# Moving VectorE's additions, row moments and a sigmoid within the slots of an attention stage (one core)

## The chip, the cores and the metric

The kernel runs on one core of one Trainium2 chip. The metric is the device time of one execution in microseconds (us). Engines are named as the profile does: PE is TensorE, PEld its weight loads, DVE is VectorE, ACT is ScalarE, POOL is GpSimd, SP is SyncE. Each engine runs its own list of instructions in the order in which it is written; semaphores join the lists.

## The reference

A block of feed-forward, attention, feed-forward on x of 16 sequences x 256 rows x 128 columns, all float32:

```python
x = x + 0.5 * ffn(layernorm(x))      # ffn: 64 experts, each row goes to 8 of them, and a shared expert
x = x + attn(layernorm(x))           # 16 heads of 64, causal softmax over 256 rows
x = x + 0.5 * ffn(layernorm(x))      # the same ffn weights

scores = sigmoid(x @ gate_w.T)       # the router: 64 scores a row
# bias is added; the best 4 of 8 groups by the sum of their two best; the 8 best experts in these;
# weights are their scores, divided by their sum, times 2.5
y = sum_e w[e] * (silu(x @ Wg[e]) * (x @ Wu[e])) @ Wd[e]
```

## The kernel before

Everything is written by hand for each engine: a function `slot` for each of them, and loops that call it. There are three stages. `ffn_first` does the first feed-forward: four chunks of 512 rows through all experts ("dense"), and four chunks whose rows are sorted by expert, written to a buffer in device memory, computed in tiles ("sparse") and gathered again. `attention` does the middle part, and `ffn_second` the last one, dense and sparse chunks again.

The change is in `attention`. It runs over 64 steps: step k does four heads (quad k % 4) of sequence k // 4. An engine's `slot(k)` works at several steps at once. In slot k TensorE projects q, k and v of step k, applies the output weights of step k-2, transposes the probabilities of step k-1 and computes the scores of step k in two halves (pair 0, pair 1), and last multiplies the probabilities of step k-1 with its values. ScalarE computes the exponentials of step k-1, copies q, k, the transposed probabilities and v out of PSUM, and in some slots a router's exponential. VectorE's slot k holds, in this order:

- `copy_o(k-2)` (L1468), the copy of the attention output out of a bank that TensorE needs back for `project_v(k)` (L1183). TensorE waits there for `oT_done`.
- `normalise(k-1)` for both pairs (L1454, L1459);
- `front_apply` and `ln_apply` (L1418, L976), a layernorm's scaling, in some slots;
- `add`, three additions of gathered rows of the first feed-forward to x (L535), in slots 4 to 46;
- `ln_moments` (L964 to L969) in slots with k % 4 == 3, and `front_moments` (L1406 to L1411) in ten slots;
- `maxima` of pair 0 (L1476 to L1480), which waits for TensorE's scores of this very slot, pair 0; ScalarE's exponentials wait for it;
- `update_x` (L1487) in slots with k % 4 == 1;
- `routing(k)`: the sigmoid's end (`front_sigmoid`, L1424 and L1427), and up to four steps of the routing of the second feed-forward (L288 and on); in the late slots the plan and the places of the rows;
- `maxima` of pair 1, then `xT_low` (L982) in slots with k % 4 == 1.

The router of the second feed-forward is worked into these slots as "fronts". A front starts at slot s (`FRONTS`: 0, 4, 8, ... 32, and 37): its moments in slot s+6, its scaling and transposition in slot s+8, its logits on TensorE in slot s+9, at the end of the slot, after the scores of pair 1 (`front_logits`, L1120), its exponential on ScalarE in slot s+9 too, near the end (`front_exp`, L1309). VectorE's `front_sigmoid` is in slot s+10. Routing of a sparse chunk takes slots 14 to 19, the next 22 to 27, and so on.

```python
def front_sigmoid(b_):
    dve.wait_ge(c_exp, b_ + 1)
    V.tensor_scalar(front_score(b_), front_score(b_), 1.0, None, ALU.add).then_inc(c_plus, 1)
    dve.wait_ge(c_plus, b_ + 1)
    done = (c_half, second.score_done)[b_ % 2]
    V.reciprocal(front_score(b_), front_score(b_)).then_inc(done, 1)
```

GpSimd issues the gathers and, from slot 49, the scatters of rows (L481) for the second feed-forward; it waits for VectorE's moments in its own slots.

Of the kernel before, what the change touches and what calls it, by code (L numbers as in the profile page):

```python
# [20 lines left out]
TOPK = 8  # L21
# [985 lines left out]
GATHER_STEP, ADD_LAG = 3, 4  # L1007


def attention(nc, w, x_all, banks, psum, rows, b, mix_rows, y_rows, first, second, gathered, added):  # L1010
# [7 lines left out]
    chunk_of = [q.chunk for q in FIRST if q.sparse >= 0]  # L1018
# [8 lines left out]
    with ExitStack() as ctx:  # L1027
# [33 lines left out]
        def at(c, k):  # L1061
            return k, k // QUADS

        def moments_row(k):
            if k == 0:
                return 1
            return k // QUADS + 2 if k % QUADS == 3 and k // QUADS + 2 < NB else None

        def front_score(b_):
            half = b_ * TB % CT  # L1070
            scores = second.d.score[:, :] if b_ >= SPARSE * PER_CHUNK else b.score_k[:, b_ // PER_CHUNK, :]
            return scores[:, half * E:(half + TB) * E]

        def front_xn(b_, j):
            xn = second.d.xn[:, :, :] if b_ >= SPARSE * PER_CHUNK else b.xk[:, b_ // PER_CHUNK]
            return xn[:, b_ * TB % CT + j, :]
# [5 lines left out]
        def front_row(k, offset):  # L1082

            return FRONTS.index(k - offset) if k - offset in FRONTS else None

        def row_tiles(b):
            return slice(b * TB, (b + 1) * TB) if isinstance(b, int) else bass.ds(b * TB, TB)

        def lists_of(k):
            return range(max(GATHER_STEP * k, 0), min(max(GATHER_STEP * (k + 1), 0), SPARSE * CT * TOPK))  # L1090

        def run(engine, engine_slot):
            for k in range(STEPS + LEAD_A):
                engine_slot(0, k, True)
# [299 lines left out]
        @block.vector  # L1394
        def _(dve):
            ln_moments, ln_apply, xT_low = rows.on_vector(dve, acc)
            _, _, clear_run, route, plan, place, _ = second.on_vector(dve, k_bank)
            add = comb.on_vector(dve)
            V = nc.vector

            def front_moments(b_):
                x = x_all[:, row_tiles(b_), :]
                if b_ >= 1:
                    dve.wait_ge(c_rstd, 2 * b_)
                for j in range(TB):
                    i = V.bn_stats(b.stats[:, j, :], x[:, j, :])  # L1406
                i.then_inc(c_ln, 1)
                dve.wait_ge(c_ln, LN_STEPS * b_ + 1)
                V.memset(b.hold[:, 4:5], 0.0)
                for j in range(TB):  # L1410
                    i = V.bn_aggr(b.moments[:, j, :], b.stats[:, j, :])  # L1411
                i.then_inc(c_ln, 1)

            def front_apply(b_):
                x = x_all[:, row_tiles(b_), :]
                dve.wait_ge(c_rstd, 2 * b_ + 2)
                for j in range(TB):
                    i = V.tensor_scalar(front_xn(b_, j), x[:, j, :],  # L1418
                                        b.moments[:, j, 0:1], b.rstd[:, j:j + 1], ALU.subtract, ALU.mult)
                i.then_inc(c_ln, 1)  # L1420
# [7 lines that stand above are left out]

            def routing(k):

                if front_row(k, 10) is not None:
                    front_sigmoid(front_row(k, 10))
                for q_ in later:
                    m = 4 * (k - 2 * QUADS * q_.sparse - A_ROUTE)
                    for i in range(max(m, 0), min(m + 4, SPARSE_STEPS)):
                        route(q_, i)
                m = 4 * (k - A_HEAD)
                for i in range(max(m, 0), min(m + 4, DENSE_STEPS) if m >= 0 else 0):
                    route(head, i)
                if k == A_COUNT:  # L1440
                    plan(0)
                if k >= A_PLAN:
                    m = 4 * (k - A_PLAN) + 1
                    for i in range(m, min(m + 4, PLAN_STEPS)):
                        plan(i)
                if A_RANK <= k < A_RANK + SPARSE:
                    for i in range(PLACE_STEPS):
                        place(k - A_RANK, i)

            def normalise(c, k, pair):  # L1450
                s, _ = at(c, k)
                i = k % 2
                dve.wait_ge(exp_done, 2 * s + pair + 1)
                nc.vector.reciprocal(inv[:, i, pair, :, :], mass[:, i, pair, :, :]).then_inc(inv_done, 1)  # L1454
                dve.wait_ge(inv_done, 2 * s + pair + 1)
                for h in range(2):
                    o = (2 * pair + h) * NPB
                    for late, (a, b) in enumerate(((o, o + P), (o + P, o + NPB))):
                        m = nc.vector.tensor_scalar(prob[:, a:b], prob[:, a:b],  # L1459
                                                    inv[:, i, pair, late, h:h + 1], None, ALU.mult)  # L1460
                m.then_inc(normed, 1)

            def copy_o(c, k):
                s, _ = at(c, k)
                if not (isinstance(c, int) and c == 0 and k < 2):
                    dve.wait_ge(out_done, s - 1)
                dve.wait_ge(o_done, s + 1)
                nc.vector.tensor_copy(oT[:, k % 2, :, :], o_bank[:, :].rearrange("p (a n) -> p a n", a=2))\  # L1468
                    .then_inc(oT_done, 1)

            def maxima(c, k, pair):
                s, _ = at(c, k)
                i = k % 2
                dve.wait_ge(scores_done, 2 * s + pair + 1)
                both = banks[:, 2 * pair * 512:(2 * pair + 2) * 512].rearrange("p (h n) -> p h n", h=2)
                nc.vector.tensor_reduce(top[:, i, pair, 0, :], both[:, :, 0:P], AX_X, ALU.max)  # L1476
                nc.vector.tensor_reduce(top[:, i, pair, 1, :], both[:, :, P:NPB], AX_X, ALU.max)\
                    .then_inc(top_step, 1)
                dve.wait_ge(top_step, 2 * s + pair + 1)
                nc.vector.tensor_scalar(bias[:, i, pair, :, :], top[:, i, pair, :, :], -HD ** -0.5, None,  # L1480
                                        ALU.mult).then_inc(bias_done, 1)

            def update_x(c, k):
                _, b = at(c, k)
                dve.wait_ge(y_turned, b)
                t = x_all[:, row_tiles(b - 1), :].rearrange("p t d -> p (t d)")
                nc.vector.tensor_tensor(t, acc[:, SEQ:2 * SEQ], t, ALU.add).then_inc(x_updated, 1)  # L1487

            def slot(c, k, last):
                live = k < STEPS or not last  # L1490
                soft = k >= 1 and (k - 1 < STEPS or not last)
                b_now = at(c, k)[1]
                if k >= 2 and (k - 2 < STEPS or not last):
                    copy_o(c, k - 2)
                if soft:
                    normalise(c, k - 1, 0)
                    normalise(c, k - 1, 1)
                if front_row(k, 8) is not None:
                    front_apply(front_row(k, 8))
                if k % QUADS == 1 and b_now + 1 < NB:  # L1500
                    ln_apply(b_now + 1)
                for i in lists_of(k - ADD_LAG):
                    add(i // TOPK, (i % TOPK,), chunk_of)
                if moments_row(k) is not None:
                    ln_moments(moments_row(k))
                if front_row(k, 6) is not None:
                    front_moments(front_row(k, 6))
                if live:
                    maxima(c, k, 0)
                if k % QUADS == 1 and k >= LEAD_A:  # L1510
                    update_x(c, k)
                routing(k)
                if live:
                    maxima(c, k, 1)
                if k % QUADS == 1 and b_now + 1 < NB:
                    xT_low(b_now + 1, (k // QUADS + 1) % 2)
            clear_run()
            run(dve, slot)


# [632 lines left out]
```

## Time and profile before

| what | value |
|---|---|
| median of 3 runs | 1666.81 us (1664.28 to 1668.13) |
| profiled execution | 1664.28 us, span 1662.5 us |
| mean granted TensorE clock | 0.983 |
| busy share of the span | PE 95%, PEld 61%, DVE 72%, ACT 47%, POOL 40% |
| attention stage | from about 564 to 1143 us of the span |

Times are counted from the start of the span. A busy PE is not PE at its peak, since matmuls overlap and their ends are modelled. A bracket behind a row of the timeline is the idle time of the engine ahead of it, and what ended it. In the text V(k) is the start of TensorE's first L1183 in slot k, the place at which it needs VectorE's copy.

### The profile page before, as it was taken

The page shows a single profiled execution, that of the slowest core. Times are in us where ns is not written, and L with a number is a line of the kernel's source. Part 1 is how long each engine was busy: PE and PEld are TensorE (multiplying, and loading weights), DVE is VectorE, ACT ScalarE, POOL GpSimd, SP SyncE. Part 2 cuts the span into 40 slices and gives each one's busy share as a digit, 9 for nine tenths or more (in the row PEclk, how much of TensorE's full clock was granted, in tenths as well). Part 3 has the DMA queues.
Part 4 walks back from the last instruction along what each step waited for, and adds up shares of the span by engine and source line. Part 5 has one row for each costly group of instructions (what it writes and reads, how often), then busy time and mean ns, then how long its engine had stood idle before and what let it go on. Part 6 is the DMA issues. An engine that isn't in the chain of part 4 may idle for free. (4 is left out here: it accounts for less than half of the span.)

```text
span 1662.5 us, 27254 instructions
## 1 busy us (share of the span) xinstructions
PE 1575.8 (95%) x8683; PEld 1017.4 (61%) x8683; DVE 1199.7 (72%) x3446; ACT 777.1 (47%) x2105; POOL 670.6 (40%) x931
## 2 busy tenths in 40 slices
PE   5899999999999899999999998997998999999999
PEld 2444444444888677777777776774447896444443
DVE  4687888765455478899898978764776855778675
ACT  2333223222444477777777766774224443223222
POOL 1000088887000323443333205544881002888840
PEclk9999999999899899999999999999999999999999
DMA  9999555552566300010000001103464765656652
GB/s 184 198 254 231 146 130 141 137 142 76 152 189 189 97 17 25 25 28 22 21 22 24 14 1 33 38 31 96 117 153 132 194 188 138 145 139 147 150 132 64
DMA packets 202043, 181.31 MB, mean 109 GB/s; under 512 B 39408, under 2 KB 154288, under 8 KB 201904
## 3 DMA queue, kind: packets, MB, share of 16 engines
q1 hardware_dynamic: 175056, 132.34, 33.3%
q0 software_dynamic: 16384, 33.59, 7.3%
q10 hardware_dynamic: 10464, 13.63, 2.5%
q8 instruction: 75, 1.23, 0.3%
q14 instruction: 64, 0.52, 0.1%
HBM read 121.83 MB, written 57.67 MB: 108 GB/s over the span
## 5 line engine op out<-in xcount | busy, mean ns | idle before, releaser
L840 ACT ACTIVATE f_hid<-banks 128x512 f32<-128x512 f32 (+1 forms) x264 | 157.6, 597 | 502.0 <-PE banks L800 501.7
L481 POOL DMA_INDIRECT x_rows<-r_xk,r_idx x256 | 266.1, 1040 | 139.8 <-issue 53.6
L862 DVE TENSOR_TENSOR f_hid<-banks,f_hid 128x512 f32<-128x512 f32 (+1 forms) x264 | 181.5, 688 | 153.5 <-ACT f_hid L840 153.2
L796 PE MATMUL banks<-r_xT_d,gu 128*128 128x512 f32 x528 | 276.0, 605 | 3.9 <-DMA wd<-in_L_ffn_We_down 2.3
L812 PE MATMUL banks<-f_hid,wd 128*128 128x512 f32 x528 | 272.2, 599 | 5.7 <-DVE f_hid L875 5.6
L800 PE MATMUL banks<-r_xT_d,gu 128*128 128x512 f32 x528 | 273.9, 601 | 0.0
L517 POOL DMA_INDIRECT f_g<-y_rows,r_idx x128 | 129.8, 1014 | 161.8 <-DMA y_rows<-f2q_yq 132.3
L875 DVE TENSOR_TENSOR f_hid<-f_mix_wide,f_hid 128x512 f32<-128x512 f32 x256 | 175.6, 686 | 26.0 <-DMA f_mix_wide<-mix_rows 23.7
L517 POOL DMA_INDIRECT a_g<-y_rows,r_idx x128 | 125.2, 978 | 160.6 <-POOLq L1602 105.6
L812 PEld LDWEIGHTS banks<-f_hid,wd 128*128 128x128 f32 x528 | 99.6, 192 | 140.4 <-issue 123.1
L800 PEld LDWEIGHTS banks<-r_xT_d,gu 128*128 128x128 f32 x528 | 100.9, 191 | 130.1 <-issue 127.0
L796 PEld LDWEIGHTS banks<-r_xT_d,gu 128*128 128x128 f32 x528 | 96.6, 191 | 117.9 <-issue 107.0
L1358 ACT COPY a_probT<-banks 128x512 f32<-128x512 f32 x192 | 106.2, 588 | 101.5 <-PE banks L1221 100.6
L1459 DVE TENSOR_SCALAR a_prob<-a_prob,a_inv 128x128 f32<-128x128 f32 (+1 forms) x512 | 130.9, 324 | 4.5
L1323 ACT ACTIVATE a_prob<-banks,a_bias 128x256 f32<-128x256 f32 x256 | 127.8, 499 | 0.0
L1200 PE MATMUL banks<-a_kT,a_qT 64*128 64x128 f32 (+1 forms) x1024 | 119.3, 351 | 0.0
L1320 ACT ACTIVATE a_prob<-banks,a_bias 128x128 f32<-128x128 f32 x256 | 99.7, 389 | 30.6 <-DVE a_bias L1480 30.5
L1221 PE MATMUL banks<-ident,a_prob 128*128 128x128 f32 x768 | 106.1, 275 | 2.5 <-ACT a_qT L1333 2.0
L140 POOL MEMSET r_spare<- 128x256 f32 x324 | 106.5, 329 | 0.2
L1236 PE MATMUL banks<-a_probT,a_v 128*64 128x256 f32 (+1 forms) x1024 | 97.3, 332 | 1.5 <-ACT a_probT L1358 0.3
L1221 PEld LDWEIGHTS banks<-ident,a_prob 128*128 128x128 f32 x768 | 89.6, 142 | 11.9 <-DVE a_prob L1459 3.3
L1476 DVE TENSOR_REDUCE a_top<-banks 128x2 f32<-128x256 f32 x128 | 53.3, 417 | 59.3 <-PE banks L1204 58.7
(237 smaller groups left out, 2842.4 us busy)
## 6 DMA issues: line engine op xcount, KB each, us to landing
f_mix_wide<-mix_rows SPq DMA_DIRECT2D x124, 512.0 KB, 6.7
x_rows<-zero ACTq DMA_DIRECT2D x12, 1024.0 KB, 6.2
f1q_xq<-x_rows SPq DMA_DIRECT2D x48, 256.0 KB, 3.1
y_rows<-f1q_yq SPq DMA_DIRECT2D x48, 256.0 KB, 2.4
f2q_xq<-x_rows SPq DMA_DIRECT2D x48, 256.0 KB, 3.1
y_rows<-f2q_yq SPq DMA_DIRECT2D x48, 256.0 KB, 2.4
x_rows<-r_xk,r_idx POOLq DMA_INDIRECT x256
wd<-in_L_ffn_We_down SPq DMA_DIRECT2D x7, 512.0 KB, 9.9
```

The costliest lines, as they stand in the source:

```text
L481: nc.gpsimd.indirect_dma_start(x_rows[:, :], bass.IndirectOffsetOnAxis(ap=b.idx[:, f, CT * k + t, j:j + 1], axis=0), b.xk[:, k, t, :], Non ...
L517: nc.gpsimd.indirect_dma_start(g_buf[:, t % GBUFS, j, :], None, y_rows[:, :], bass.IndirectOffsetOnAxis(ap=b.idx[:, f, t, j:j + 1], axis=0 ...
L796: nc.tensor.matmul(gate_bank[g % 3][0:rows, :], w["gu"][:, 0, experts, :].rearrange("p e f -> p (e f)"), x, start=True, stop=True)
L800: nc.tensor.matmul(up_bank[g % 3][0:rows, :], w["gu"][:, 1, experts, :].rearrange("p e f -> p (e f)"), x, start=True, stop=True).then_inc( ...
L812: mm = nc.tensor.matmul(acc[:, :], w["wd"][0:rows, 2 * p, :], d.hid[0:rows, g % HIDS, :], start=(p == 0), stop=(p == PAIRS))
L840: nc.scalar.activation(d.hid[0:rows, g % HIDS, :], gate_bank[g % 3][0:rows, :], ACT.Silu)\
L862: nc.vector.tensor_tensor(d.hid[0:rows, g % HIDS, :], up_bank[g % 3][0:rows, :], d.hid[0:rows, g % HIDS, :], ALU.mult).then_inc(gated, 1)
L875: nc.vector.tensor_tensor(d.hid[:, g % HIDS, :], d.mix_wide[:, n % 2, p % SPREAD, :], d.hid[:, g % HIDS, :], ALU.mult).then_inc(weighted, 1)
L1200: nc.tensor.matmul(scores[pair][h][:, cols], qT[side_rows, i, pair, rows_q], kT[side_rows, i, pair, cols_k], start=(cols.start == 0), stop ...
L1221: mm = nc.tensor.transpose(bank[:, j * P:(j + 1) * P], prob[:, n * P:(n + 1) * P], w["ident"][:, :])
L1323: e = nc.scalar.activation(prob[:, o + P:o + NPB], scores[pair][h][:, P:NPB], ACT.Exp, bias=bias[:, i, pair, 1, h:h + 1], scale=HD ** -0.5 ...
L1459: m = nc.vector.tensor_scalar(prob[:, a:b], prob[:, a:b], inv[:, i, pair, late, h:h + 1], None, ALU.mult)
```

## The change

In `attention`, on VectorE alone: `front_sigmoid` goes from slot s+10 to slot s+9; the additions go from ahead of the first maxima to behind `routing`; the moments go from ahead of the first maxima to the end of the slot.

```diff
@@ -1428,8 +1428,8 @@
             def routing(k):
 
-                if front_row(k, 10) is not None:
-                    front_sigmoid(front_row(k, 10))
+                if front_row(k, 9) is not None:
+                    front_sigmoid(front_row(k, 9))
                 for q_ in later:
@@ -1499,21 +1499,21 @@
                 if k % QUADS == 1 and b_now + 1 < NB:
                     ln_apply(b_now + 1)
-                for i in lists_of(k - ADD_LAG):
-                    add(i // TOPK, (i % TOPK,), chunk_of)
-                if moments_row(k) is not None:
-                    ln_moments(moments_row(k))
-                if front_row(k, 6) is not None:
-                    front_moments(front_row(k, 6))
                 if live:
                     maxima(c, k, 0)
                 if k % QUADS == 1 and k >= LEAD_A:
                     update_x(c, k)
                 routing(k)
+                for i in lists_of(k - ADD_LAG):
+                    add(i // TOPK, (i % TOPK,), chunk_of)
                 if live:
                     maxima(c, k, 1)
                 if k % QUADS == 1 and b_now + 1 < NB:
                     xT_low(b_now + 1, (k // QUADS + 1) % 2)
+                if moments_row(k) is not None:
+                    ln_moments(moments_row(k))
+                if front_row(k, 6) is not None:
+                    front_moments(front_row(k, 6))
```

## Rows read from the trace of the kernel before

**Rows 1.** Chain of waits, 567 to 1143 us: us in total, times, longest.

```profile
PE banks L1183 <- DVE a_oT L1468: 16.2, 13, 2.0
```

**Rows 2.** Timeline of PE: V(21), V(22), V(23), V(29), V(42), V(48), V(52).

```profile
748.86 0.28 PE L1183 MATMUL banks<-pv_hi,n_xT_hi 128*128 128x256 f32 x1
...
757.95 0.28 PE L1183 MATMUL banks<-pv_hi,n_xT_hi 128*128 128x256 f32 x1
...
767.56 0.35 PE L1183 MATMUL banks<-pv_hi,n_xT_hi 128*128 128x256 f32 x1 [1.07 <-DVE a_oT L1468]
...
820.52 0.28 PE L1183 MATMUL banks<-pv_hi,n_xT_hi 128*128 128x256 f32 x1
...
936.95 0.28 PE L1183 MATMUL banks<-pv_hi,n_xT_hi 128*128 128x256 f32 x1
...
991.69 0.38 PE L1183 MATMUL banks<-pv_hi,n_xT_hi 128*128 128x256 f32 x1 [2.01 <-DVE a_oT L1468]
...
1033.68 0.36 PE L1183 MATMUL banks<-pv_hi,n_xT_hi 128*128 128x256 f32 x1 [1.82 <-DVE a_oT L1468]
```

**Rows 3.** Timeline of DVE, slot 23 and the copy that opens slot 24.

```profile
766.73 0.69 DVE L1468 COPY a_oT<-banks 128x512 f32<-128x512 f32 x1
...
769.75 0.35 DVE L535 SCALAR_TENSOR_TENSOR x_all<-a_g,r_w,x_all 128x128 f32<-128x128 f32 x1
...
770.78 0.48 DVE L964 BATCH_NORM_STATS2 n_stats<-x_all 128x6 f32<-128x128 f32 x2
...
771.46 0.39 DVE L1476 TENSOR_REDUCE a_top<-banks 128x2 f32<-128x256 f32 x1
...
772.57 0.18 DVE L303 TENSOR_TENSOR r_l<-r_l 128x32 f32<-128x32 f32 x1
...
774.76 0.69 DVE L1468 COPY a_oT<-banks 128x512 f32<-128x512 f32 x1
```

**Rows 4.** Timeline of DVE in slots 21, 22, 25, 26, 28, 48 and 52.

```profile
750.77 0.60 DVE L976 TENSOR_SCALAR n_xn<-x_all,n_moments,n_rstd 128x128 f32<-128x128 f32 x2
...
756.65 0.69 DVE L1468 COPY a_oT<-banks 128x512 f32<-128x512 f32 x1 [0.37 <-PE banks L1236]
...
762.50 0.22 DVE L1424 TENSOR_SCALAR r_score_k<-r_score_k 128x128 f32<-128x128 f32 x1
...
763.74 0.42 DVE L288 TENSOR_TENSOR r_biased<-r_score_k,gate_bias 128x256 f32<-128x256 f32 x1
...
791.97 0.42 DVE L982 TENSOR_TENSOR n_xT_lo<-banks,n_xT_hi 128x256 fp32r<-128x256 f32 x1
...
792.38 0.69 DVE L1468 COPY a_oT<-banks 128x512 f32<-128x512 f32 x1
...
810.72 0.69 DVE L1468 COPY a_oT<-banks 128x512 f32<-128x512 f32 x1 [0.33 <-PE banks L1236]
...
996.79 0.43 DVE L1476 TENSOR_REDUCE a_top<-banks 128x2 f32<-128x256 f32 x1 [2.83 <-PE banks L1204]
...
1037.15 0.42 DVE L1476 TENSOR_REDUCE a_top<-banks 128x2 f32<-128x256 f32 x1 [1.01 <-PE banks L1204]
```

**Rows 5.** Timeline of ACT, slot 21: the router's exponential.

```profile
755.12 0.28 ACT L1309 ACTIVATE r_score_k<-banks 128x128 f32<-128x128 f32 x1 [0.61 <-PE banks L1120]
```

**Rows 6.** Waits of DVE, slots 22 to 27.

```profile
DVE a_inv L1454 <- ACT a_prob L1323: 0.6, 3, 0.3
```

**Rows 7.** Waits of DVE, slots 42 to 47.

```profile
DVE a_top L1476 <- PE banks L1204: 2.3, 4, 0.8
DVE a_oT L1468 <- PE banks L1236: 1.1, 3, 0.7
...
DVE a_inv L1454 <- ACT a_prob L1323: 0.7, 3, 0.3
```

**Rows 8.** Busy times and granted clock (PEclk), slot 48.

```profile
992.00:994.00 2.00, 2.00 (x9) 1.82 (x8) 1.86 (x8) 1.67 (x6) 0.00 (x0) 0.50 0.00 0
```

**Rows 9.** Timeline of POOL at the end of the attention stage.

```profile
1144.09 0.96 POOL L481 DMA_INDIRECT x_rows<-r_xk,r_idx  x1 [41.03 <-POOLq L1027]
```

## The prediction

> **What bounds the kernel now.** I read the page first, for the engines' shares: TensorE is busy 95% of the span and VectorE 72%, so on the average VectorE looks free. Then I read the chain of waits over the attention stage alone, since the change lies there. TensorE waits for nothing there as much as for VectorE's copy `copy_o`, 16.2 us in 13 places [rows 1]. Last I read both engines' timelines slot by slot, with V(k) as the mark. They show two kinds of slot. In most, TensorE runs through: slot 21 takes 757.95 - 748.86 = 9.09 us [rows 2], which is its own work, and VectorE has waits left. In slot 22 VectorE has sigmoid, routing and moments at once, and V(23) comes at 767.56 after a stall of 1.07 us: the slot takes 9.61 us [rows 2]. There VectorE runs without a pause from one copy to the next: 766.73 to 774.76, 8.03 us for slot 23 [rows 3]. So VectorE is nearly as long as TensorE in slots 14 to 19 of every eight, and a pause that is put into it there is paid in full. The eight slots 21 to 28 take 820.52 - 748.86 = 71.66 us [rows 2].
>
> Two distances rule what follows. V(k) can't come before VectorE's copy plus 0.83 us (766.73 to 767.56) [rows 2, 3]. The scores of pair 0 are TensorE's work of the same slot, and VectorE sees them 3.47 us after V(k) (1033.68 to 1037.15, a slot in which it waited for them) [rows 2, 4]. So when the copy sets V(k), the first maxima starts at the earliest 4.30 us after the copy. The copy and the normalising ahead of it take 3.02 us (766.73 to 769.75) [rows 3]. Between the two lie 1.28 us that something else has to fill.
>
> **Part 1: the additions and the moments leave the place ahead of the first maxima.** They take 1.03 us (769.75 to 770.78) and 0.68 us (770.78 to 771.46) [rows 3]; now they fill just that gap, and the maxima in slot 23 waits for nothing. Moved behind it, they cost the same, but the 1.28 us are idle. Only `ln_apply` or `front_apply` still stands there, 0.52 us (750.77 to 751.29, where the next instruction starts; 0.60 as the row has it) [rows 4]. No instruction, no DMA and no semaphore is added. What comes earlier is the first maxima, but never before 4.30 us; ScalarE, which waits for it, is still at its copies then. GpSimd gets the moments about one maxima, a routing and the additions later in the slot; it had 41.03 us left at the stage's end [rows 9], and its gathers run more than a slot ahead of the additions. I cost that at nothing; without the cover it would be up to 5 us for each of the two late moments.
>
> **Part 2: the sigmoid in slot s+9.** The logits stand behind the scores of pair 1 in TensorE's slot, so the router's exponential runs on ScalarE at 755.12 and ends at 755.40, 6.57 us after V(21) with the semaphore's 0.03 [rows 2, 5]. VectorE is ready for it after the first maxima (1.11 us, 771.46 to 772.57 [rows 3]) and `update_x` (0.42, taken like `xT_low` of the same size [rows 4]), 3.47 + 1.11 + 0.42 = 5.00 us after V. It stands still for 1.57 us, or 1.67 where V was late by a stall (the first matmuls after one take 0.10 longer). Behind the waiting sigmoid are queued the routing steps, the additions, the second maxima, `xT_low` and the next copy, and TensorE waits for the copy, ScalarE for the maxima. From the exponential on: sigmoid 1.24 (762.50 to 763.74) [rows 4], additions 1.03, maxima 1.11, `xT_low` 0.41 (791.97 to 792.38) [rows 4], and 0.83 to V. Slot 21 then takes 6.57 + 4.62 = 11.2 us, and 2.1 more than now. Slot 22 loses a sigmoid of 1.24, and gets 1.28 of idle time for it.
>
> **The sum over a cycle.** Slots 22 to 27 run copy to copy from 756.65 to 810.72, 54.07 us [rows 4]. Waits in it that vanish: 0.6 [rows 6] and 0.33 ahead of the last copy [rows 4]; 53.1 is left. Two sigmoids go (slots 22 and 26), one comes (25): -1.2. Idle ahead of the first maxima: 6 x 1.28 less 2 x 0.52 = +6.6. The wait for the exponential in slot 25: +1.7. That makes 60.2. With slot 28, in which VectorE needs 4.30 + 2 x 1.11 + 1.03 = 7.6 and TensorE's 8.5 holds, and slot 21 at 11.2, the cycle takes 79.9 instead of 71.66: +8.2.
>
> - three cycles, slots 13 to 36: +24.7
> - slot 37 like 21: +2.1. Slots 38 to 41 like 22 to 25: now 756.65 to 792.38, 35.7 us [rows 4]; less 0.5 of waits, plus 4 x 1.28 - 1.04 + 1.7, 41.0: +5.3
> - slot 9 like 21: +2.1
> - slots 42 to 47: now 54.74 from V to V, and on VectorE from 935.65 (1.30 ahead of V(42), as in slot 22) to 990.86 (0.83 ahead of V(48)), 55.2 us [rows 2, 4]. Less waits of 4.1 [rows 7], less one sigmoid net 1.24, plus 7.7 - 1.04 of idle time and 1.6 for the exponential in slot 46: 58.2: +3.4
> - slot 51, whose moments now come behind everything: +0.7
> - other slots have more waiting on VectorE than is added: 0
>
> Sum: +38.3 us.
>
> **The granted clock.** After the stall of 2.01 us ahead of V(48) the clock fell from 2.4 to 1.2 GHz: 0.50 in 992 to 994 us [rows 2, 8]. The scores of pair 0 came at 996.79, 5.10 us after V instead of 3.47: 1.63 lost [rows 4]. After the stall of 1.82 us it did not fall: there they came after 3.47 [rows 2, 4]. The new order has ten stalls above 2.01 us: slots 9, 13, 21, 29, 37 and 46 at 2.1 to 2.3, and 17, 25, 33 and 41 at 3.4, since these have routing behind the sigmoid too. The one of slot 48 shrinks to about 1.6. Bounds: -1.6 (no fall) to 10 x 1.63 - 1.6 = +14.7. I take the four long ones and half of the others, seven falls, at 1.2 us each, as part of a fall can lie in the stall itself: 8.4 - 1.6 = +6.8. [...]
>
> **Forecast.** 1664.28 + 38.3 + 6.8 = 1709.4, against the profiled execution; the runs' median lies 2.5 above it. I say 1710 us. What comes after the stage starts together at its end: GpSimd takes up its scatters at 1144.09, released by the block's end [rows 9], so a later end shifts everything by the same amount.
>
> **Rivals.**
>
> - *The load is evened* (faster). The sigmoid leaves the slot where it meets the routing, the ready maxima comes earlier for ScalarE, and the stalls of slots 14, 18 and so on vanish: all of the 16.2 us at best [rows 1], 1664 - 11 = 1653 for the sigmoid slots alone (each cycle has two, 1.2 and 1.5 us). It decides if the exponential is there within 5.0 us of V, before VectorE comes to it; it is there after 6.57 [rows 2, 5]. 4%.
> - *Hidden* (no change): TensorE is the longer engine in most slots, and 28% of VectorE is idle. It would need waits of over 1.28 us in each of slots 22 to 27; they have 0.9 together [rows 4, 6]. 1665 us, 3%.
> - *Only the sigmoid costs*: the idle time ahead of the maxima is made good by exponentials that come earlier, and ten waits of 2.1 us are left, less some 5 of old stalls: 1680 us. Against it: TensorE waits for the copy, and that stands behind the whole slot. 8%.
> - *The clock falls at all ten, and a slower TensorE delays the scores and causes further stalls*: 38.3 + 14.7 and as many again in half of the slots 14, 18 and so on: 1717 to 1726. For it: one fall of one stall above 2 us. 15%.
> - The forecast: 70%.
>
> Change from before within 0.2% can't be told here. Faster 0.05, same 0.03, slower 0.92. Range 1690 to 1726: the low end takes the slot sum a third too high and no fall, the high end the rival with the clock.
>
> **What would show it.** On VectorE a wait for TensorE's L1204 ahead of the first maxima in nearly every slot, 1.28 us in slots 14 to 19. A wait of about 1.6 us for ScalarE's L1309 ahead of the sigmoid, ten times. TensorE's wait for the copy up from 16.2 to some 55 us. V(29) - V(21) near 80 us. The stages outside unchanged. It would be wrong if the scores or the exponential came earlier in the slot than V + 3.47 and V + 6.57, or if the durations on VectorE shrank because fewer of them fall together with others.

## The result, and the profile after

The changed kernel takes 1705.37 us (median of 4 runs, 1704.16 to 1706.74) against 1665.55 us before (4 runs, 1663.11 to 1668.13): 39.8 us more, ratio 1.024, 95% interval 1.022 to 1.0259. The forecast was 1710 us.

The profiled execution took 1704.02 us, its span 1702.3. The work is the same: the same 27254 instructions, TensorE's in the same order. What changed is who stands and waits. First the chain of waits in the attention stage, 567 to 1183 us (us in total, times, longest), of the changed kernel:

```profile
DVE a_top L1476 <- PE banks L1204: 97.5, 78, 5.3
...
PE banks L1183 <- DVE a_oT L1468: 46.5, 35, 2.8
...
DVE r_score_k L1424 <- ACT r_score_k L1309: 11.7, 8, 1.5
...
DVE a_score_head L1424 <- ACT a_score_head L1309: 3.0, 2, 1.5
```

TensorE's wait for the copy went from 16.2 us in 13 places [rows 1] to 46.5 in 35. VectorE waits 97.5 us ahead of the maxima (58.7 before). And it stands still ahead of the sigmoid ten times, 14.7 us in all, which it never did before.

Next TensorE's timeline in the changed kernel: V(21), V(22), V(23), V(25), V(26) and V(29), the same marks as [rows 2].

```profile
760.08 0.28 PE L1183 MATMUL banks<-pv_hi,n_xT_hi 128*128 128x256 f32 x1
...
771.02 0.36 PE L1183 MATMUL banks<-pv_hi,n_xT_hi 128*128 128x256 f32 x1 [1.69 <-DVE a_oT L1468]
...
781.01 0.36 PE L1183 MATMUL banks<-pv_hi,n_xT_hi 128*128 128x256 f32 x1 [1.38 <-DVE a_oT L1468]
...
799.61 0.35 PE L1183 MATMUL banks<-pv_hi,n_xT_hi 128*128 128x256 f32 x1 [0.61 <-DVE a_oT L1468]
...
811.78 0.36 PE L1183 MATMUL banks<-pv_hi,n_xT_hi 128*128 128x256 f32 x1 [2.83 <-DVE a_oT L1468]
...
841.10 0.28 PE L1183 MATMUL banks<-pv_hi,n_xT_hi 128*128 128x256 f32 x1
```

Slot 21 took 9.09 us and takes 771.02 - 760.08 = 10.94. The slot after it, 9.61 before, takes 9.99, and slot 25 takes 12.17. The eight slots 21 to 28 took 71.66 us and take 81.02.

Where that comes from can be read on VectorE, here in slots 21 and 22 (the first copy is that of slot 21, the second that of slot 22):

```profile
758.75 0.69 DVE L1468 COPY a_oT<-banks 128x512 f32<-128x512 f32 x1 [0.37 <-PE banks L1236]
...
763.46 0.42 DVE L1476 TENSOR_REDUCE a_top<-banks 128x2 f32<-128x256 f32 x1 [0.83 <-PE banks L1204]
...
766.65 0.23 DVE L1424 TENSOR_SCALAR r_score_k<-r_score_k 128x128 f32<-128x128 f32 x1 [1.46 <-ACT r_score_k L1309]
...
767.79 1.03 DVE L535 SCALAR_TENSOR_TENSOR x_all<-a_g,r_w,x_all 128x128 f32<-128x128 f32 x3
...
768.74 0.41 DVE L1476 TENSOR_REDUCE a_top<-banks 128x2 f32<-128x256 f32 x1
...
769.86 0.42 DVE L982 TENSOR_TENSOR n_xT_lo<-banks,n_xT_hi 128x256 fp32r<-128x256 f32 x1
...
770.19 0.68 DVE L1468 COPY a_oT<-banks 128x512 f32<-128x512 f32 x1
...
774.48 0.42 DVE L1476 TENSOR_REDUCE a_top<-banks 128x2 f32<-128x256 f32 x1 [1.35 <-PE banks L1204]
...
777.48 1.00 DVE L535 SCALAR_TENSOR_TENSOR x_all<-a_g,r_w,x_all 128x128 f32<-128x128 f32 x3
...
780.20 0.66 DVE L1468 COPY a_oT<-banks 128x512 f32<-128x512 f32 x1
```

In slot 21 the maxima is through early, but then 1.46 us pass ahead of the sigmoid, and what is behind it (additions at 767.79, second maxima at 768.74, copy at 770.19) is late by that and by the sigmoid. In slot 22 the sigmoid is gone, and still the slot isn't shorter: the first maxima waits 1.35 us for scores of its own slot, at the place that the additions and the moments filled before. It starts 4.29 us after the copy (770.19 to 774.48). The router's exponential itself is where it was, 6.27 us after V(21) as in [rows 5]:

```profile
766.35 0.28 ACT L1309 ACTIVATE r_score_k<-banks 128x128 f32<-128x128 f32 x1 [0.61 <-PE banks L1120]
```

The clock fell at places where it did not before. One is slot 26, behind the stall of 2.83 us; first the window (busy times of the engines, then the granted clock), then VectorE's row that was late for it, 5.06 us after V(26):

```profile
812.00:814.50 2.50, 2.50 (x14) 2.15 (x13) 1.85 (x9) 1.42 (x5) 0.00 (x0) 0.70 0.00 0
```

```profile
816.84 0.42 DVE L1476 TENSOR_REDUCE a_top<-banks 128x2 f32<-128x256 f32 x1 [2.95 <-PE banks L1204]
```

The stages around were not touched. GpSimd takes up its scatters when the attention stage has ended, after 35.80 us without work (41.03 before [rows 9]), at 1184.33 instead of 1144.09:

```profile
1184.33 0.96 POOL L481 DMA_INDIRECT x_rows<-r_xk,r_idx  x1 [35.80 <-POOLq L1027]
```

From V(0) to V(63) the stage took 559.55 us and takes 597.90: +38.4 of the span's +39.8. V(0) came 1.9 us later as well, ahead of the stage, where the two kernels are the same. Over all the profiled kernels here V(0) lies between 562.7 and 571.6 us, so a few us between two single executions can come from ahead of the stage.

### The profile page after: what moved, and what is told of

It reads as the page before. It is cut to its first block and busy times, and to the rows that moved or that the text cites. A ratio compares the mean times of both kernels' runs of the same rounds, so it can differ in the third digit from the quotient of the medians.

```text
span 1702.3 us, 27254 instructions
## 1 busy us (share of the span) xinstructions
PE 1583.8 (93%) x8683; PEld 1021.4 (60%) x8683; DVE 1195.8 (70%) x3446; ACT 777.5 (46%) x2105; POOL 672.1 (39%) x931
## 5 line engine op out<-in xcount | busy, mean ns | idle before, releaser
L875 DVE TENSOR_TENSOR f_hid<-f_mix_wide,f_hid 128x512 f32<-128x512 f32 x256 | 175.7, 686 | 30.7 <-DMA f_mix_wide<-mix_rows 28.4
L1476 DVE TENSOR_REDUCE a_top<-banks 128x2 f32<-128x256 f32 x128 | 54.0, 422 | 97.5 <-PE banks L1204 97.5
## 6 DMA issues: line engine op xcount, KB each, us to landing
wd<-in_L_ffn_We_down SPq DMA_DIRECT2D x7, 512.0 KB, 10.7
```

The source lines that it names most:

```text
L875: nc.vector.tensor_tensor(d.hid[:, g % HIDS, :], d.mix_wide[:, n % 2, p % SPREAD, :], d.hid[:, g % HIDS, :], ALU.mult).then_inc(weighted, 1)
```

## The experiments

The experiments ran in three groups, each against the kernel before on the same chip: 1664.66, 1665.42 and 1663.79 us (the change itself against 1665.55). Line numbers shift by a few with an edit: a_oT is always the copy and a_top the maxima. "Cycle" is V(21) to V(29) in the profiled execution, 71.66 before and 81.02 after.

| kernel | median us | ratio to before (95%) | cycle us |
|---|---|---|---|
| the change | 1705.37 | 1.024 (1.022 to 1.0259) | 81.02 |
| sigmoid alone | 1671.87 | 1.0042 (1.0027 to 1.0057) | 72.65 |
| additions alone | 1681.78 | 1.0123 (1.0083 to 1.0164) | 75.12 |
| moments alone | 1672.70 | 1.0051 (1.0037 to 1.0065) | 74.26 |
| additions and moments | 1697.80 | 1.0205 (1.0175 to 1.0234) | 78.82 |
| change, sigmoid last in its slot | 1684.67 | 1.0112 (1.0098 to 1.0127) | 76.40 |
| change, routing first | 1674.72 | 1.0053 (1.0039 to 1.0068) | 73.16 |
| before, routing spread | 1656.22 | 0.9937 (0.9923 to 0.995) | 68.68 |
| before, head chunk first | 1658.61 | 0.996 (0.9947 to 0.9974) | 71.59 |
| both of these | 1648.91 | 0.9902 (0.9884 to 0.992) | 68.75 |
| both, and the places parted | 1643.93 | 0.9875 (0.9855 to 0.9895) | 68.66 |

### The sigmoid alone

```diff
-                if front_row(k, 10) is not None:
-                    front_sigmoid(front_row(k, 10))
+                if front_row(k, 9) is not None:
+                    front_sigmoid(front_row(k, 9))
```

> The sigmoid alone in slot s+9; additions and moments stay ahead of the first maxima. My theory (a wait in VectorE's list is paid behind it, and the slot that loses the sigmoid gives back what it was over TensorE's length): slots 9, 13, 21 +0.8 us each, slots 17 +2.0, slots 14 and 18 back to about 8.8 (-0.8 and -1.0), slot 48 without its fall of the clock (-1.6): +3 us in all, 1667 to 1673. Rival 'only the sigmoid costs': 10 x 2.1 or most of the 39.8 us that the whole change cost, 1680 to 1705. Rival 'the load is evened': faster, 1655 to 1662.

Measured: +7.2 us. TensorE's V(21), V(22), V(26) and V(29) in this kernel:

```profile
751.59 0.28 PE L1183 MATMUL banks<-pv_hi,n_xT_hi 128*128 128x256 f32 x1
...
761.52 0.35 PE L1183 MATMUL banks<-pv_hi,n_xT_hi 128*128 128x256 f32 x1 [0.68 <-DVE a_oT L1468]
...
798.28 0.36 PE L1183 MATMUL banks<-pv_hi,n_xT_hi 128*128 128x256 f32 x1 [1.91 <-DVE a_oT L1468]
...
824.24 0.28 PE L1183 MATMUL banks<-pv_hi,n_xT_hi 128*128 128x256 f32 x1
```

Slot 21 takes 9.93 (+0.84), slot 25 11.16 (+2.07), as expected; slot 22 is back at 8.58. Slot 26, 9.88 before, takes 8.99. So the early sigmoid costs 0.84 and 2.07 us in its own two slots of a cycle and gives 1.03 and 0.89 back in the slots behind them. The sum was put some 4 us too low: I had counted on the clock's fall in slot 48 to vanish, and it did, but in the profiled execution the clock fell in slots 18, 34 and 52 instead. "Most of the 39.8 us" and "faster" are both out.

### The additions alone, the moments alone

```diff
-                for i in lists_of(k - ADD_LAG):
-                    add(i // TOPK, (i % TOPK,), chunk_of)
...
                 routing(k)
+                for i in lists_of(k - ADD_LAG):
+                    add(i // TOPK, (i % TOPK,), chunk_of)
```

> The additions alone behind the routing; moments ahead of the first maxima, sigmoid in slot s+10. My theory: in slots in which the copy sets TensorE's start the first maxima then waits, and the additions' 1.0 us comes on top: slot 14 +1.0, 16 +0.8, 17 +0.5, 18 +0.9, slots 13 and 20 to 21 nothing: 3.3 us a cycle, some +14 us in all, 1675 to 1684. Rival 'only the sigmoid costs': no change, 1663 to 1668.

> The moments alone at the slot's end; additions and sigmoid as before. My theory: the additions still fill most of the gap ahead of the first maxima, so only slots 14 and 18 lose about 0.6 each, slots 43, 47 and 51 up to 0.7 each: +6 us, 1668 to 1675. Rival 'only the sigmoid costs': no change. Rival 'the moments matter as much as the additions': +14 or more.

(The second kernel moves only `ln_moments` and `front_moments`, to the place that they have in the change.)

Measured: +17.1 us for the additions, +8.0 for the moments. V(22) and V(23), first with the additions moved, then with the moments:

```profile
762.12 0.28 PE L1183 MATMUL banks<-pv_hi,n_xT_hi 128*128 128x256 f32 x1
...
772.81 0.36 PE L1183 MATMUL banks<-pv_hi,n_xT_hi 128*128 128x256 f32 x1 [2.18 <-DVE a_oT L1468]
```

```profile
761.58 0.28 PE L1183 MATMUL banks<-pv_hi,n_xT_hi 128*128 128x256 f32 x1
...
771.80 0.36 PE L1183 MATMUL banks<-pv_hi,n_xT_hi 128*128 128x256 f32 x1 [1.71 <-DVE a_oT L1468]
```

Slot 22 alone, V(22) to V(23), went from 9.61 to 10.69 with the additions (+1.08), and to 10.22 with the moments (+0.61); slots 16 and 24 lost 0.8 with the additions and nothing with the moments. In these slots it came as forecast. With the additions alone the clock fell in slots 15 and 48. With the moments alone it also fell, beside slot 48, in slots 19 and 27 of the profiled execution; these two slots took 10.09 and 10.06 us; slot 35, the same place a cycle later without a fall, took 8.43. That is 3.3 us of the 8.0.

### Additions and moments together, without the sigmoid

The edit is the change without its first hunk.

> Additions and moments moved, the sigmoid left in slot s+10: the change without its first part. My theory: slots 14 and 18 +1.6 each (VectorE's sigmoid, routing, additions, maxima and moments all behind the first maxima), 15, 16 +0.8, 17 +0.5, 19 +0.3: 5.7 us a cycle, some +27 us, and a fall of the clock or two: 1688 to 1698. Then the sigmoid's move costs some 12 us on top of it. Rival 'only the sigmoid costs': 1663 to 1668. More than the sum of the additions alone and the moments alone (+14 and +6), since both together empty the gap.

Measured: +33.1 us. TensorE's V(22) and V(23), and VectorE in slot 22:

```profile
764.11 0.28 PE L1183 MATMUL banks<-pv_hi,n_xT_hi 128*128 128x256 f32 x1
...
775.24 0.36 PE L1183 MATMUL banks<-pv_hi,n_xT_hi 128*128 128x256 f32 x1 [2.59 <-DVE a_oT L1468]
```

```profile
762.81 0.69 DVE L1468 COPY a_oT<-banks 128x512 f32<-128x512 f32 x1 [0.18 <-PE banks L1236]
...
767.47 0.42 DVE L1476 TENSOR_REDUCE a_top<-banks 128x2 f32<-128x256 f32 x1 [1.43 <-PE banks L1204]
...
768.60 0.22 DVE L1424 TENSOR_SCALAR r_score_k<-r_score_k 128x128 f32<-128x128 f32 x1
...
774.43 0.66 DVE L1468 COPY a_oT<-banks 128x512 f32<-128x512 f32 x1
```

VectorE waits 1.43 us ahead of the maxima, and then the sigmoid, four routing steps, additions, maxima and moments follow without a pause: 11.13 us from V to V (9.61 before). The two moves together cost more than their sum (33.1 against 17.1 + 8.0), for two reasons. Either move leaves something in the gap, both leave none: slot 23 takes 8.50 us before, 8.62 with the additions moved, 8.44 with the moments, and 9.26 with both. And stalls of 2.2 to 2.9 us follow, behind which the granted clock fell to 0.5 seven times in the stage, against two and three times with one move alone. I had counted on a fall or two and some +27 us.

What the sigmoid's move adds on top is less than the 12 us that I had expected, and not well fixed: 6.7 us by the medians (39.8 less 33.1), but only 1.3 us from V(0) to V(63) of the two profiled executions, 596.6 us here and 597.9 for the change. It puts two waits into each cycle, shortens one of the two long stalls of a cycle (2.59 us ahead of V(23) becomes 1.38, while the one of 2.8 us moves from V(27) to V(26)), and there are three falls of the clock in place of seven.

### The change, with the sigmoid last in its slot

```diff
-                if front_row(k, 9) is not None:
-                    front_sigmoid(front_row(k, 9))
...
                 if front_row(k, 6) is not None:
                     front_moments(front_row(k, 6))
+                if front_row(k, 9) is not None:
+                    front_sigmoid(front_row(k, 9))
```

> The changed kernel, with the sigmoid still in slot s+9 but behind everything else of the slot, where the router's exponential has long been done. My theory: the wait of about 1.5 us vanishes from ten slots (9, 13, 21 from 10.9 to 9.4 us, 17 from 12.2 to 10.7), and stalls get too short for a fall of the clock: -15 to -19 us against the changed kernel, 1686 to 1691. Rival 'the sigmoid's load counts, not its wait': no difference, 1704. Rival 'the order of the rest is harmless': back to 1665 to 1672.

Measured: 1684.67 us, 20.7 less than the change. V(21) and V(22), and VectorE in slot 21:

```profile
756.16 0.28 PE L1183 MATMUL banks<-pv_hi,n_xT_hi 128*128 128x256 f32 x1
...
765.59 0.35 PE L1183 MATMUL banks<-pv_hi,n_xT_hi 128*128 128x256 f32 x1 [0.18 <-DVE a_oT L1466]
```

```profile
762.23 0.42 DVE L1474 TENSOR_REDUCE a_top<-banks 128x2 f32<-128x256 f32 x1
...
763.70 0.22 DVE L1424 TENSOR_SCALAR r_score_k<-r_score_k 128x128 f32<-128x128 f32 x1
...
764.82 0.63 DVE L1466 COPY a_oT<-banks 128x512 f32<-128x512 f32 x1
```

The sigmoid has the same slot and the same load, and waits for nothing at 763.70. Slot 21 takes 9.43 instead of 10.94, slot 25 10.62 instead of 12.17, as expected. What cost there was the wait and what was queued behind it, not the load. The total is 1 us below the range; of three falls of the clock one is left, in slot 52.

This kernel differs from the one before it, additions and moments alone, only in the sigmoid's place, and it is the faster one: +19.3 us against +33.1. Slot 22, in which the sigmoid met the routing, takes 9.98 us instead of 11.13, and there is one fall of the clock instead of seven. So with additions and moments moved, taking the sigmoid out of the crowded slot is a gain, as long as it stands where it need not wait.

### The change, with the routing steps in the gap

```diff
+                for q_ in later:
+                    m = 4 * (k - 2 * QUADS * q_.sparse - A_ROUTE)
+                    for i in range(max(m, 0), min(m + 4, SPARSE_STEPS)):
+                        route(q_, i)
                 if live:
                     maxima(c, k, 0)
```

(The same four lines go out of `routing`.)

> The changed kernel, with the routing steps of the sparse chunks ahead of the first maxima, in the gap that additions and moments left (they can stand there since their scores are done a slot earlier). My theory (the gap of 1.28 us is lost only if nothing stands in it, no matter what): slot 14 from 9.96 to 8.8, 15 from 9.26 to 8.5, 16 from 9.36 to 8.5, 17 from 12.17 to 11.0, 18 from 10.37 to 8.9: -5.7 us a cycle, -22 to -27 us against the changed kernel, 1678 to 1684. Rival 'it is the early additions that are needed, for the gathers' sake': no gain, 1700 to 1706.

Measured: 1674.72 us, 30.7 less than the change. V(22) and V(23), and VectorE in slot 23:

```profile
761.84 0.36 PE L1183 MATMUL banks<-pv_hi,n_xT_hi 128*128 128x256 f32 x1 [1.69 <-DVE a_oT L1464]
...
770.39 0.36 PE L1183 MATMUL banks<-pv_hi,n_xT_hi 128*128 128x256 f32 x1
```

```profile
772.46 0.18 DVE L303 TENSOR_TENSOR r_l<-r_l 128x32 f32<-128x32 f32 x1
...
773.83 0.42 DVE L1472 TENSOR_REDUCE a_top<-banks 128x2 f32<-128x256 f32 x1 [0.28 <-PE banks L1204]
...
774.96 1.12 DVE L535 SCALAR_TENSOR_TENSOR x_all<-a_g,r_w,x_all 128x128 f32<-128x128 f32 x3
```

The first four routing steps of slot 23 stand where the additions stood, the maxima waits 0.28 us instead of 1.3, and slot 22 takes 8.55. Three quarters of the loss are gone with the additions and the moments still where the change put them. So it isn't these that have to be early: work of another kind in the gap does as well. Not all of the gain is the gap of 1.28 us ahead of the maxima. In slot 25 (12.17 us in the change, 10.82 here) the slot's length is set by the second wait, that for the exponential, and the 1.35 us are gained because the routing steps are no longer queued behind it; four slots of the stage are of this kind. The gain was 4 us above the range that I had expected; instead of three falls of the clock there is one, in slot 47, and I had not counted on that.

### The kernel before, with the routing spread

```diff
+ROUTE_AT = (0, 1, 5, 9, 13, 14, 17, 19, 23)
+ROUTE_LAST = (0, 4, 8, 12, 16, 20, 23)
...
-                    m = 4 * (k - 2 * QUADS * q_.sparse - A_ROUTE)
-                    for i in range(max(m, 0), min(m + 4, SPARSE_STEPS)):
+                    n = k - 2 * QUADS * q_.sparse - A_ROUTE
+                    bounds = ROUTE_AT if q_.sparse < SPARSE - 1 else ROUTE_LAST
+                    for i in range(bounds[n], bounds[n + 1]) if 0 <= n < len(bounds) - 1 else ():
                         route(q_, i)
```

> The kernel before, with the 23 routing steps of the first three sparse chunks spread over eight slots by each slot's room (1, 4, 4, 4, 1, 3, 2, 4 steps) instead of four a slot in six. My theory: the stalls ahead of V(15) and V(19) and their likes vanish, 9.61 and 9.88 us go to 8.4 to 8.6: -2.7 us a cycle, -8 us in all, 1655 to 1659. Rival 'VectorE's load is the same, so its time is': no change.

Measured: 1656.22 us, -9.2. V(21) and V(29):

```profile
749.99 0.28 PE L1185 MATMUL banks<-pv_hi,n_xT_hi 128*128 128x256 f32 x1
...
818.67 0.28 PE L1185 MATMUL banks<-pv_hi,n_xT_hi 128*128 128x256 f32 x1
```

68.68 us for the cycle, with no stall in it: slots 22 and 26 take 8.39, TensorE's own length. VectorE does the same work in these eight slots as before. Its average load is the same, its distribution isn't. (In this profiled execution the clock did not fall in slot 48 either, behind the same stall of 2.02 us; slot 48 takes 9.37 us instead of 10.99, 1.6 us of the 10.7 by which V(0) to V(63) is shorter.)

### The kernel before, with the head chunk's steps ahead of the maxima

```diff
+HEAD_AT = (0, 1, 5, 8, 11, 14, 17, 21, 25)
...
+            def head_steps(k):
+                n = k - A_HEAD
+                for i in range(HEAD_AT[n], HEAD_AT[n + 1]) if 0 <= n < len(HEAD_AT) - 1 else ():
+                    route(head, i)
...
-                m = 4 * (k - A_HEAD)
-                for i in range(max(m, 0), min(m + 4, DENSE_STEPS) if m >= 0 else 0):
-                    route(head, i)
+                if k == A_HEAD:
+                    head_steps(k)
...
+                if k > A_HEAD:
+                    head_steps(k)
                 if live:
                     maxima(c, k, 0)
```

> The kernel before, with the 25 routing steps of the head chunk ahead of the first maxima from slot 48 on, where there are no additions any more to fill the gap, and spread over slots 47 to 54. My theory: slot 47 from 10.55 to 9.1, so no fall of the clock in slot 48 (10.99 to 9.5), 49 -0.6, 51 -1.0: -4.5 us, 1658 to 1662. Rival: rank and place hold these slots anyway, and only the fall of the clock goes: -1.6 to -2, 1663.

Measured: 1658.61 us, -6.8. Slots 47 to 51 went from 10.55, 10.99, 10.99, 9.44, 10.57 to 9.04, 9.36, 10.31, 9.33, 9.36: 5.1 us. The forecast held to within 0.3 us in each slot; the rest of the 6.8 is within the spread of the runs.

### Both, and further

The first of the next two holds the last two edits together. The second parts the places too:

```diff
-ROUTE_LAST = (0, 4, 8, 12, 16, 20, 23)
+ROUTE_LAST = (0, 1, 6, 11, 16, 17, 23)
-HEAD_AT = (0, 1, 5, 8, 11, 14, 17, 21, 25)
+HEAD_AT = (0, 1, 4, 7, 10, 12, 16, 20, 25)
...
                 if A_RANK <= k < A_RANK + SPARSE:
-                    for i in range(PLACE_STEPS):
-                        place(k - A_RANK, i)
+                    place(k - A_RANK, 0)
...
-                if k > A_HEAD:
+                if A_RANK < k <= A_RANK + SPARSE:
+                    for i in range(1, PLACE_STEPS):
+                        place(k - A_RANK - 1, i)
+                if k > A_RANK + 3:
                     head_steps(k)
                 if live:
                     maxima(c, k, 0)
```

(In `routing` the head chunk's steps run for k up to A_RANK + 3.)

> The kernel before with the spread routing steps and the head chunk's steps ahead of the first maxima, both at once. My theory: they act in different slots and share only the fall of the clock in slot 48, so the gains add up less 1.6: 9.2 + 6.8 - 1.6 = 14 us, 1649 to 1654. Rival 'another engine takes over': the gains fall short of it, 1655 or more.

> As both at once, and further: the last sparse chunk's steps spread (1, 5, 5, 5, 1, 6), and in slots 48 to 51 only the first step of the places, which reads TensorE's ranks, stays behind the wait; the other three go ahead of the next slot's first maxima. My theory: slots 38 and 42 to 8.6 to 9 (-1.5 in sum), slots 48 to 51 from 9.4, 10.3, 9.3, 9.4 to 8.4, 9.1, 8.5, 8.6 (-4): -5 us against both at once, 1645 to 1649. Rival: what is waited for is the rank itself, so the gain is below 1 us in these slots.

Measured: 1648.91 us (-14.9) and 1643.93 us (-19.9). The first is 9.2 + 6.8 less 1.1 us: the gains add up, less about the one fall of the clock that they share, and no other engine takes over. In the last kernel TensorE's wait for the copy in the stage is down from 16.2 us to 1.5, in two places (L1186 is the same matmul there):

```profile
PE banks L1186 <- DVE a_oT L1475: 1.5, 2, 1.0
```

Slots 48 to 51 take 8.61, 8.95, 8.52 and 8.52, so the rank's own wait was not what held them. Not all of the last sparse chunk's spreading paid: slot 43, which got six steps and has two sets of moments, went from 8.47 to 9.54.

## Why the prediction was right, and where a step missed

**What bounds the stage: right.** TensorE's mark V(k) goes by VectorE's copy plus 0.83 us wherever VectorE's slot is the longer one, and the first maxima can't start before 4.30 us after that copy. After the change that distance is 4.29 us in slot 22, and the wait there is in slots 14 to 19, 22 to 27 and so on, 0.7 to 1.4 us long (2.9 in slots 26 and 42, where the clock had fallen).

**Part 1: right.** Additions and moments alone cost 33.1 us, some of it by falls of the clock. The empty gap of 1.28 us is the cause of the rest: with routing steps in it the waits ahead of the maxima go from 1.3 us to 0.3 or none in slots 22 and 23, and the changed kernel is 30.7 us faster. That figure also holds what the steps gained at the second wait and by two falls fewer. That GpSimd's later moments would cost nothing held too: 35.80 us of its 41.03 were left.

**Part 2: the mechanism was right, its size too large.** Slot 21 was put at 11.2 us and takes 10.94, slot 25 at 12.5 and takes 12.17. The wait itself, 1.46 us instead of 1.57, changes nothing, since the exponential sets its end. Three terms behind the exponential were taken too long. From the sigmoid to the additions it is 1.14 us (766.65 to 767.79) and not 1.24, since the routing step that followed it before waits for its result and the additions don't. `xT_low` takes 0.33 (769.86 to 770.19) and not 0.41; the copy that I measured it up to came as late as TensorE let it. The additions take 0.95 here (767.79 to 768.74) and 1.03 in slot 23. That is 0.26 us in each such slot. So the stalls of slots 9, 13, 21, 29, 37 came to 1.56 to 1.69 us, not 2.1 or more.

**The sum.** By the marks, before and after, with the falls of the clock taken out at 1.6 each:

| slots | predicted | measured |
|---|---|---|
| 9 | +2.1 | +1.7 |
| 13 to 36 | +24.7 | +24.8, of it one fall: +23.2 |
| 37 to 41 | +7.4 | +6.8 |
| 42 to 47 | +3.4 | +4.8, of it one fall: +3.3 |
| 51 | +0.7 | +0.6 |
| others | 0 | -0.4 |
| slots in all | +38.3 | +35.2 |
| clock | +6.8 | +3.1 |
| outside V(0) to V(63) | 0 | +1.4 |

The sum was 45.1 us and the two profiled executions differ by 39.7. Slots and clock were both too high, by 3.1 and 3.7 us. The 1.4 us outside the stage, which no term held, hide a part of that.

**The granted clock: the step that missed.** I had seven new falls at 1.2 us, less the old one: +6.8. There were three (slots 26, 42 and 52) at 1.5 to 1.6 us, less the one of slot 48: +3.1. Two causes: the six stalls that I had put just above 2.01 us were at most 1.7 or, ahead of V(47), 1.93, and none of them led to a fall. And of the four long ones, all of 2.83 us, two did and two didn't. The third fall came behind a stall of 2.45 us ahead of V(52), which I had not listed, though its cause, the late moments in slot 51, was in my sum.

The Trainium skill (TensorE: Matmul & The Clock Gate, section HAM oscillation — how this bites in real kernels) has a kernel in which TensorE waits about 3 to 5 us for a DMA transfer in every pass of a loop and starts each pass at the low clock. TensorE's stalls for the copy in this trace are shorter, at most 2.83 us, and the longest, which comes back four times, was followed by a fall twice.

**The other rivals.** *The clock falls at all ten* is out: three falls, and 1705 us against its 1717 to 1726. *The load is evened* needed the exponential within 5.0 us of V; it came after 6.27, and the sigmoid alone in slot s+9 made the kernel slower by 7.2 us. The idea in it is not empty: slots 22 and 26 did get shorter, by 1.03 and 0.89 us, and with the sigmoid last in slot s+9 the evening won against slot s+10 (+19.3 against +33.1). The wait outweighed it. *Hidden* is out by the additions alone. *Only the sigmoid costs*, at 1680, had the shares the wrong way round: without the sigmoid's move it is +33.1.

**One number missed in what I said would show it:** TensorE's wait for the copy was to go to some 55 us and is 46.5. I had added the whole of the slots' sum to the 16.2 us. Some 3 us are lacking because the slots came out shorter. A lateness of 1.85 us in slot 21 shows as a stall of 1.69 only, too, as the first matmuls behind a stall take longer; I did not work out the rest.

## What to carry to other kernels

An engine with a fixed order has places where it can only wait for another engine's work of the same round; what stands ahead of such a place is free up to the length of the gap, and moved behind it costs its full time in each round in which this engine is the longer one (with the additions moved, +1.08 us in slot 22 and nothing in slot 21). So look at where in the round a dependent result becomes ready (here 3.47 and 6.57 us after the mark), put work that needs nothing ahead of it, and give each round only as much as it has room for: the same steps, spread by the room of each slot, made the kernel 0.6% faster than before, and with the gaps of the late slots filled 1.25%. A reading that must wait goes as far back in the round as its user allows, since everything queued behind it pays.

## What the runs showed of the hardware

Equal stalls of TensorE are not followed by equal clocks. The stall ahead of V(48), 2.01 to 2.02 us in three kernels, was followed by a fall to 0.5 in two of them (before, additions alone) and by none in the third (routing spread); the stall ahead of V(52), 1.81 to 1.82 us in four, by a fall in one; the same stall at 2.45 us in five, by a fall in three. What decides between them these runs don't settle. A fall mostly cost 1.5 to 1.8 us of its slot. It cost 1.3 in slots 18 and 34 of the sigmoid alone (10.3 us against 8.99 in slot 26), where without it VectorE holds the slot at 8.99, and 2.8 in slot 48 of additions and moments (12.20 us against 9.36), where the clock stayed low about twice as long. So where two profiles of such kernels differ by a few us, the falls are to be counted first: seven against three, as in two of the kernels here, are 6 to 8 us.

An instruction's time to the next one on VectorE depends on what the next one needs: from the sigmoid's first instruction to the one behind the sigmoid it is 1.24 us if that one waits for the reciprocal's result [rows 4], 1.14 if it doesn't.
